# A layer of 32 experts that normalises node tiles inside its own loop, ahead of a graph layer

## What was changed

The expert layer's loop has its first turn taken out. In each later turn VectorE does one piece of the normalisation of the pair before after each choice: two statistics, three, two, one and one small operations on two columns, nothing, and the two normalised tiles. GpSimd raises two columns to the power in a loop of its own. After the last turn the last pair's pieces follow one after the other, while TensorE runs 12 products of constants into a bank that nobody reads. The graph layer's opening leaves out statistics, power and normalisation; TensorE waits only for the first copy on VectorE and transposes.

```diff
     return ap.unsqueeze(2).to_broadcast([ap.shape[0], ap.shape[1], n])
 
 
+def keep_running(nc, K, bank, n):
+
+
+    for _ in range(n):
+        nc.tensor.matmul(K.PS[:, bank, 0:P], K.IDENT[:], K.ONES[:], start=True, stop=True)
+
+
 def open_stage(nc, name):
 
 
...
 
 
 def norm_project_stage(nc, K, name, W, n, per, dest, bias=None, twice=False, affine=False, row=None,
-                       loads=(), arrival=None, fill=None, rows_in=None):
+                       loads=(), arrival=None, fill=None, rows_in=None, normed_in=False):
 
 
 
...
 
                 if row is not None and row[3] is None:
                     link(nc.vector.tensor_copy(row[0], row[4].to_broadcast(row[0].shape)))
-                variance(0)
+                if not normed_in:
+                    variance(0)
                 for c in range(len(chunks)):
 
-                    if c + 1 < len(chunks):
+                    if c + 1 < len(chunks) and not normed_in:
                         variance(c + 1)
-                    norm(c)
+                    if not normed_in:
+                        norm(c)
                     if bias is not None and c:
                         take(c - 1)
                 if bias is not None:
...
             def _(pool):
                 if arrival:
                     arrival.fetch(pool, 0)
-                for c, (t0, k) in enumerate(chunks):
+                for c, (t0, k) in enumerate(chunks if not normed_in else ()):
                     if arrival and c + 1 < len(chunks):
                         arrival.fetch(pool, c + 1)
                     pool.wait_ge(var_ready, c + 1)
...
             @block.tensor
             def _(pe):
                 for c in range(len(chunks)):
-                    pe.wait_ge(normed, c + 1)
+                    if not normed_in:
+                        pe.wait_ge(normed, c + 1)
+                    elif c == 0 and row is not None:
+                        pe.wait_ge(dve, 1)
                     for g, t, k in ending_in(tgroups, c):
                         if g >= 3:
 
...
         SB = sb("scores", [P, NP], F32)
         WS = sb("source_weights", [P, P], F32)
         norm_project_stage(nc, K, "p3", K.WP3[:], P + 2, 3, lambda t, k: HP[:, t:t + k, :], bias=K.BP3[:],
-                           row=(WS[:], K.BP3[:, P:P + 1], SB, None, K.WP3[:, P:P + 1]))
+                           row=(WS[:], K.BP3[:, P:P + 1], SB, None, K.WP3[:, P:P + 1]), normed_in=True)
         SEND = sb("send", [P, T], I32)
         weighted_sum_stage(nc, K, HP, SB, SEND, D["slots3"], out, prefetch)
 
...
         with sems:
             ready, hidden, active, chosen, used, added, dve = (sem("ready"), sem("hidden"), sem("active"), sem("chosen"),
                                                                sem("used"), sem("added"), sem("dve"))
-            biased = sem("biased")
+            biased, var_ready, rstd_ready = sem("biased"), sem("var_ready"), sem("rstd_ready")
+            ST, M = sb("stats", [P, 2, 6], F32), sb("moments", [P, 6, 2], F32)
             with nc.Block() as block:
+
+                @block.gpsimd
+                def _(pool):
+                    with pool.Fori(0, T // 2) as c:
+                        pool.wait_ge(var_ready, c + 1)
+                        nc.gpsimd.tensor_tensor(M[:, 5, :], M[:, 4, :], K.NEG_HALF[:, 0:2], ALU.pow).then_inc(rstd_ready, 1)
 
                 @block.tensor
                 def _(pe):
...
                                 last = nc.tensor.matmul(K.PS[:, 4 + a, 0:P], OHT[:, bass.ds(2 * P * c + a * P, P)], BS[:, s, :],
                                                         start=False, stop=(s == 2))
                         last.then_inc(biased, 1)
+                    keep_running(nc, K, 7, 12)
 
                 @block.scalar
                 def _(act):
...
                     v.sem_inc(chosen, RING)
                     v.sem_inc(used, RING)
                     v.sem_inc(added, 1)
-                    with v.Fori(0, T // 2) as c:
-                        for k in range(HT):
-                            v.wait_ge(active, HT * c + k + 1)
-
-                            v.wait_ge(used, HT * c + k + 1)
-                            nc.vector.scalar_tensor_tensor(G[:, k % RING, :], EB[:, bass.ds(2 * P * c, 2 * P)], EP[:, k:k + 1],
-                                                           G0[:, k % RING, :], ALU.is_equal, ALU.mult).then_inc(chosen, 1)
+
+                    def choose_step(c, k):
+                        v.wait_ge(active, HT * c + k + 1)
+
+                        v.wait_ge(used, HT * c + k + 1)
+                        nc.vector.scalar_tensor_tensor(G[:, k % RING, :], EB[:, bass.ds(2 * P * c, 2 * P)], EP[:, k:k + 1],
+                                                       G0[:, k % RING, :], ALU.is_equal, ALU.mult).then_inc(chosen, 1)
+
+                    def add_pair(c):
                         v.wait_ge(biased, c + 1)
                         x = K.X[:, bass.ds(2 * c, 2), :]
                         nc.vector.scalar_tensor_tensor(x, K.PS[:, 4:6, 0:P], 0.0, x, ALU.max, ALU.add).then_inc(added, 1)
+
+                    def norm_piece(c, k, base):
+
+
+                        tiles = [K.X[:, bass.ds(2 * c + (a - 2), 1), :].rearrange("p a d -> p (a d)") for a in range(2)]
+                        if k == 0:
+                            v.wait_ge(added, c + 1)
+                            v.wait_ge(dve, base)
+                            nc.vector.bn_stats(ST[:, 0, :], tiles[0])
+                            nc.vector.bn_stats(ST[:, 1, :], tiles[1]).then_inc(dve, 1)
+                        if k == 1:
+                            v.wait_ge(dve, base + 1)
+                            nc.vector.tensor_tensor(M[:, 0, :], ST[:, :, 1], ST[:, :, 4], ALU.add)
+                            nc.vector.tensor_tensor(M[:, 1, :], ST[:, :, 1], ST[:, :, 4], ALU.subtract)
+                            nc.vector.tensor_tensor(M[:, 2, :], ST[:, :, 2], ST[:, :, 5], ALU.add).then_inc(dve, 1)
+                        if k == 2:
+                            v.wait_ge(dve, base + 2)
+                            nc.vector.tensor_scalar(M[:, 0, :], M[:, 0, :], 0.5, None, ALU.mult)
+                            nc.vector.tensor_tensor(M[:, 3, :], M[:, 1, :], M[:, 1, :], ALU.mult).then_inc(dve, 1)
+                        if k == 3:
+                            v.wait_ge(dve, base + 3)
+                            nc.vector.scalar_tensor_tensor(M[:, 2, :], M[:, 3, :], P / 4.0, M[:, 2, :], ALU.mult, ALU.add)\
+                                .then_inc(dve, 1)
+                        if k == 4:
+                            v.wait_ge(dve, base + 4)
+                            nc.vector.tensor_scalar(M[:, 4, :], M[:, 2, :], 1.0 / P, LN_EPS, ALU.mult, ALU.add)\
+                                .then_inc(var_ready, 1)
+                        if k in (6, 7):
+                            a = k - 6
+                            v.wait_ge(rstd_ready, c)
+                            last = nc.vector.tensor_scalar(K.XN[:, bass.ds(2 * c + (a - 2), 1), :].rearrange("p a d -> p (a d)"),
+                                                           tiles[a], M[:, 0, a:a + 1], M[:, 5, a:a + 1], ALU.subtract, ALU.mult)
+                            if a:
+                                last.then_inc(dve, 1)
+
+                    first = link.n
+                    for k in range(HT):
+                        choose_step(0, k)
+                    add_pair(0)
+                    with v.Fori(1, T // 2) as c:
+                        for k in range(HT):
+                            choose_step(c, k)
+                            norm_piece(c, k, 5 * c + (first - 5))
+                        add_pair(c)
+                    for k in range(HT):
+                        norm_piece(T // 2, k, 5 * (T // 2) + (first - 5))
+
 
 
 def pair_route_stage(nc, K, name, LG, E, R, BLOCK, NB, W, ROWS, SEND, WROW, EXPERT_F):
```

## The program it belongs to

```python
def _layernorm(x, axis=-1, eps=1e-05):
    m = jnp.mean(x, axis=axis, keepdims=True)
    v = jnp.var(x, axis=axis, keepdims=True)
    return (x - m) / jnp.sqrt(v + eps)
...
    def _L2_ffn_ref(x, router_w, router_b, W1, b1, W2, b2):
...
        logits = xf @ router_w.T + router_b
        idx = jnp.argmax(logits, axis=-1)
        w1t = jnp.take(W1, idx, axis=0)
        h = jnp.einsum('nd,ndh->nh', xf, w1t) + jnp.take(b1, idx, axis=0)
        h = jax.nn.relu(h)
        w2t = jnp.take(W2, idx, axis=0)
        out = jnp.einsum('nh,nhd->nd', h, w2t) + jnp.take(b2, idx, axis=0)
        out = jax.nn.relu(out)
...
    def _L3_gnn_ref(node_embeddings, adj_matrix, W_w, W_b, a_src, a_dst, a_b):
...
        H = node_embeddings @ W_w.T + W_b
        e = (H @ a_src)[:, None] + (H @ a_dst)[None, :] + a_b
...
    x = x + _L2_ffn_ref(_layernorm(x, axis=-1), L2_ffn_router_w, L2_ffn_router_b, L2_ffn_W1, L2_ffn_b1, L2_ffn_W2, L2_ffn_b2)[0]
    x = x + _L3_gnn_ref(_layernorm(x, axis=-1), adj, L3_gnn_W_w, L3_gnn_W_b, L3_gnn_a_src, L3_gnn_a_dst, L3_gnn_a_b)
```

## Baseline

| what | value |
|---|---|
| median of 3 runs | 2079.4 us |
| the profiled execution, its own time | 2078.28 us |
| its span in the profile | 2076.5 us |
| loop of the expert layer | 1631 to 1745 us: TensorE busy 105.38 us of 114, VectorE 52.69, ScalarE 49.13; granted clock 0.98 |
| opening of the graph layer | 1745 to 1765 us: TensorE busy 10.82 us of 20, VectorE 17.49, GpSimd 5.79; granted clock 0.74 |
| its rest | 1765 to 1780 us: TensorE 8.45 us of 15, VectorE 4.07, ScalarE 5.57; granted clock 0.95 |

### Its profile

One profiled execution on the slowest core, in us unless ns is written; L12 is line 12 of the kernel. 1 busy time (PEld: TensorE's weight loads), 2 busy tenths in 40 slices (PEclk: granted clock), 3 DMA queues, 4 the chain that ended last, 5 costly groups with the idle time before them and its releaser, 6 DMA issues. The chain is left out here.

```text
span 2076.5 us, 32541 instructions
## 1 busy us (share of the span) xinstructions
PE 1683.2 (81%) x10527; PEld 1319.2 (64%) x10528; DVE 1355.4 (65%) x3358; ACT 964.3 (46%) x1124; POOL 414.4 (20%) x439
## 2 busy tenths in 40 slices
PE   4489799888984698759999976994698897799676
PEld 2244355555552587659999975783455686799665
DVE  4744699999998535555666664446424546678747
ACT  2422799999993253333333322331432343655322
POOL 1000000000000347311333335662001001002335
PEclk9699999999997599879999997996798799999988
DMA  1888322222271217560000004662000000400142
GB/s 65 336 312 318 96 50 68 60 56 51 69 123 20 73 48 195 167 178 1 11 10 10 11 13 152 192 193 72 0 0 23 0 0 1 112 12 32 49 110 70
DMA packets 156146, 174.28 MB, mean 84 GB/s; under 512 B 71863, under 2 KB 135425, under 8 KB 151959
## 3 DMA queue, kind: packets, MB, share of 16 engines
q1 hardware_dynamic: 141679, 136.91, 23.3%
q0 software_dynamic: 13808, 33.86, 5.1%
q10 hardware_dynamic: 576, 2.52, 0.3%
HBM read 125.00 MB, written 50.91 MB: 85 GB/s over the span
## 5 line engine op out<-in xcount | busy, mean ns | idle before, releaser
L713 ACT ACTIVATE head_loop_step<-head_loop_scores,head_loop_bigd 128x1664 fp8e4<-128x1664 f32 x232 | 371.1, 1671 | 18.7 <-DVE head_loop_masked L736 17.0
L778 PE MATMUL psum<-head_loop_masked,head_loop_parts 128*102 128x512 fp8e4 (+1 forms) x1664 | 330.4, 351 | 51.3 <-DVE head_loop_masked L736 49.9
L778 PEld LDWEIGHTS psum<-head_loop_masked,head_loop_parts 128*102 128x102 bf16 x1664 | 185.6, 130 | 192.2 <-issue 98.0
L736 DVE TENSOR_TENSOR head_loop_masked<-head_loop_step,edge 128x416 uint32<-128x416 uint32 x416 | 224.4, 582 | 2.4 <-ACT head_loop_step L713 1.9
L755 DVE TENSOR_SCALAR head_loop_step<-head_loop_scores,head_loop_negd 128x1664 uint8<-128x1664 f32 x184 | 198.3, 1078 | 4.0 <-DMA head_loop_scores<-head_scores 4.0
L1186 ACT ACTIVATE cosine_probs<-psum 128x512 f32<-128x512 f32 x169 | 101.0, 598 | 208.8 <-PE psum L1347 207.7
L1370 PEld LDWEIGHTS psum<-g_x,cosine_masked 128*128 128x128 f32 x1352 | 174.4, 191 | 11.8 <-DVE cosine_masked L1220 3.9
L1347 PE MATMUL psum<-normed_t,g_qt 128*128 (+1 forms) x684 | 178.2, 384 | 3.8 <-DVEq L1213 3.8
L1370 PE MATMUL psum<-g_x,cosine_masked 128*128 128x129 f32 x1352 | 180.4, 276 | 0.3
L1220 DVE SCALAR_TENSOR_TENSOR cosine_masked<-edge,cosine_probs 128x512 f32<-128x512 f32 (+1 forms) x169 | 121.5, 719 | 81.1 <-ACT cosine_probs L1186 42.4
L1772 PE MATMUL psum<-g_hp,weighted_weights 128*128 128x129 f32 x1352 | 158.5, 278 | 5.8 <-DVE weighted_weights L1712 5.6
(11 more groups left out here) (438 smaller groups left out, 2802.8 us busy)
## 6 DMA issues: line engine op xcount, KB each, us to landing
normed<-in_adj SPq DMA_DIRECT2D x12, 1664.0 KB, 8.6
g_a<-in_adj SPq DMA_DIRECT2D x11, 1664.0 KB, 8.5
expert_slots<-zero SPq DMA_DIRECT2D x1, 14784.0 KB, 54.2
head_loop_scores<-head_scores SPq DMA_DIRECT2D x16, 832.0 KB
head_loop_parts<-head_parts SPq DMA_DIRECT2D x16, 663.0 KB, 7.5
f0m_w<-in_f_w SPq DMA_DIRECT2D x25, 257.0 KB, 3.2
head_parts<-g_xall SPq DMA_DIRECT2D x1, 5304.0 KB, 20.1
edge<-in_adj SPq DMA_DIRECT2D x3, 1664.0 KB, 10.4
```

What stands on the lines that cost most here:

```text
L713: nc.scalar.activation(ST[:, step % RING, :].bitcast(FP8), SB[:, q, :], ACT.Sigmoid, bias=BD[:, j, h:h + 1], scale=BIG, saturate=False).th ...
L736: nc.vector.tensor_tensor(ME[:, slot, :].rearrange("p (t i) -> p t i", i=P).bitcast(U32), ST[:, step % RING, :].rearrange("p (t i) -> p t ...
L778: last = nc.tensor.matmul(K.PS[0:C, 4 * q + b, 0:n], XH[:, q, j, :], ME[:, masked_slot(q, j), at:at + n].bitcast(FP8), start=(j == 0), sto ...
```

## Timing with the edit

The kernel needs nearly the same time, 0.24% more.

The changed kernel took 2080.97 us (median of 20 runs, 2075.52 to 2089.03), the kernel before 2076.51 us (20 runs, 2071.06 to 2081.13). The ratio is 1.0024, with a 95% interval of 1.0014 to 1.0035: about 5 us slower, where 3 us less were forecast (2076.2 us, counted from 2079.4, the median of the first three runs of the kernel before).

The account below looks back on a forecast made before the run. TensorE was taken to bound the expert loop, with room on VectorE. 1.5 us lost in the loop, 2.4 won at the hand-over and 2.2 by the clock made about 3 us less: 2076.2 us, range 2072.5 to 2079.8.

Parts of the forecast that it names:

- The loop loses 1 to 2.5 us, say 1.5.: Expert loop: two statistics make the second choice 0.1 to 0.2 us late per turn, over 12 turns about 1.5 us lost.
- Waits and addresses: Expert loop: beside the two statistics' 0.43 us, these were to cost some tenths between the first and second choice.
- At the hand-over the last pair's pieces take about 3 us, then the barrier of 1.53 and the copy of 0.23.: Hand-over after the loop: statistics and moments about 1.5 us, power under 1.02, normalised tiles some 0.6, then barrier and copy.
- 2.4 were forecast: Hand-over: the graph layer's first transpose was to come near 1749.8, 2.4 us earlier.
- The products keep TensorE at speed, worth about 2.2 us.: Graph layer's opening: 12 extra products keep TensorE's clock up, about 2.2 us won; two chances in three.
- The later chunks gain nothing from VectorE's saved work.: Opening's later chunks: they wait for TensorE and ScalarE in turn, so VectorE's saved work buys nothing.
- The strongest way to the other side: Each turn loses 0.6 us by late choices, GpSimd's last power delays the barrier, clock still low: 2084 us.

## Afterwards

### Why the prediction was wrong

The prediction was 3 us less; the kernel became about 5 us slower (ratio 1.0024, 1.0014 to 1.0035). The main cause is GpSimd's drain at the end of the expert loop's block, an instruction on its queue that the barrier behind the block waits for. It takes 8.14 us. Before, GpSimd had no work in that block and drained beside the loop's first turn; the change gives it a power for every pair, so it drains after the last one, and the barrier waits: 9.05 us from the last normalised tile to the next layer's first instruction, against 1.53 us from the last sum before. With the drain alone taken out of the changed kernel that gap was 1.61 us, the stretch to the next layer 7.44 us shorter, and the kernel took 2076.99 us against 2078.11 (0.9990, no longer told apart from the kernel before). With the drain alone made late in the old kernel, with no work added, the gap was 9.23 us and the kernel slower, 2080.60 us against 2078.11 (1.0022, 1.0008 to 1.0035). With the drain kept and only the 12 products of constants taken out, the changed kernel was still slower, 2080.38 us against 2077.80 (1.0012, 1.0002 to 1.0022).

Step by step:

- **The loop loses 1 to 2.5 us, say 1.5.** Wrong, but small. The second choice began 0.79 us after the first, with two statistics between, and TensorE loaded it at the same 1.31 us as before. The stretch of the loop became 0.69 us shorter. Waits and addresses were counted as some tenths and cost next to nothing.
- **At the hand-over the last pair's pieces take about 3 us, then the barrier of 1.53 and the copy of 0.23.** The pieces were sized right (1741.71 to 1744.66 is 2.95 us). The failed step is the barrier: the 1.53 us were taken as the barrier's own price, though they were what was left of it when GpSimd had drained long before. Giving GpSimd work at the end of the block brought its drain of 8.14 us into the row. Without the drain, the first transpose came 5.27 us after the last sum began (1745.27 to 1750.54) against 7.77 before: 2.50 us won, where 2.4 were forecast.
- **The products keep TensorE at speed, worth about 2.2 us.** Over the changed kernel's idle of 9.99 us they couldn't: the first four transposes took 1.11 us, as before. With the drain gone the idle was 2.55 us, the four transposes took 0.66 us, but then the granted clock fell to 0.54 for 3.5 us within the opening; the products won 0.73 us there. The term of 2.2 us was sized too large.
- **The later chunks gain nothing from VectorE's saved work.** The stretch from the copy to the next stage became 5.89 us shorter, nearly all of it because statistics, power and normalisation of the first chunk left it (5.59 us from the copy's end, 1746.65, to the first transpose, 1752.24, before; now 0.05). The rest of the opening stayed with TensorE and ScalarE in turn.
- **The strongest way to the other side** named a last power on GpSimd that delays the barrier, with late choices and a low clock. The direction was right; the delay was the drain behind that power and not the power (0.69 us), and the choices were not late.
- **Not in the prediction at all:** the 12 products make TensorE's code longer, and in the last expert stage a 16 KB block of code now loads just as the second expert's scattered rows finish landing; the last two packets start only when it ends. That stage took 93.14 us instead of 90.91. With the products moved ahead of the loop, where they take nothing from the hand-over, it took 93.24 us; with them taken out 90.89 (drain kept) and 90.91 (drain gone too). So the change's 5.41 us (in the profiles, from the expert stage to the end) are 7.44 from the drain and about 2.3 from the code load, less about 4 that the change wins without both. So run, the kernel took 2071.32 us against 2078.11, 0.9974 (0.9963 to 0.9986), and the same stretch of its profile was 4.01 us shorter than before. That this comes near the forecast's 3 us is luck in part: hand-over and opening together won 2.73 us, near the 2.4, but neither the 1.5 us lost in the loop nor the 2.2 us won by the clock came.

### What to carry to other kernels

Before an idle engine gets work near the end of a block, read the queue rows of the block's end: a drain that ran unseen beside the work is moved to the critical path, and its length, not the new work's, is the price. Where it is not needed for the data, end the block without it, as 13 other blocks of this kernel do. In this kernel another 2.3 us were lost by where a block of code loaded; compare stages that were not touched before a difference is put down to the change.

### What was not expected of the hardware

- GpSimd's drain at the end of a block took 8144 ns with nothing in front of it, and the same 8.19 us after a power ended (1744.02 to 1752.21). The drain ahead of clearing the semaphores took 0.22 us. Why this one is so long was not tried.
- One load of 16 KB of code at the end of a GpSimd scatter went with a drain of 6.8 to 7.2 us instead of 5.9, and the delay did not heal: the fifth issue of an expert took up to 1.47 us where it had taken 1.14, until VectorE waited 2.26 us at the end. It happened in each of the three profiles with the products and in none of the four without; that the block is TensorE's is inferred from its moving with TensorE's code alone. The last two packets started as the block ended, and the drain ended 1.28 us after the last packet, against 0.58 us in the four without; loads in the middle of a scatter left the drain at 5.7 to 5.8 us. Why the drain takes longer after the late packets, and why the later fifth issues slow down, stays open.
- After products up to 1747.98 and 2.55 us of idling TensorE still had its 2.4 GHz, worked 2 us, and then ran at 1.2 GHz (granted clock 0.54 from 1752.7 to 1756.2) although it was busy.
